# A semaphore per transpose slot, rows normalised half a stage earlier, and the last pass's rows turned ahead of most weights

**Profile.** How to read it: one execution, slowest core, us unless ns; L and a number is a source line. 1 busy time by engine, 2 the same in 40 slices (tenths; PEclk the granted TensorE clock), 3 DMA queues, 4 the chain that set the end, 5 groups by cost and what they waited for, 6 DMA issues and landing times.

```text
span 7656.4 us, 96574 instructions; the slowest of 8 cores (7617.2 to 7656.4 us)
## 1 busy us (share of the span) xinstructions
PE 7549.7 (99%) x34848; PEld 3415.4 (45%) x34848; DVE 2860.4 (37%) x4136; ACT 1474.7 (19%) x2003; POOL 463.2 (6%) x1004
## 2 busy tenths in 40 slices
PE   7999999999999999999999999999999999999999
PEld 3444444444444444444444444444444444444444
DVE  2323232333323232323224444325555555555222
ACT  1111111111111211111112333331111111111111
POOL 1201000000000000000000000110000000000000
PEclk9999999999999999999999999999999999999999
DMA  8565533333333333333335334422232322223632
GB/s 170 175 145 133 122 99 99 99 100 107 109 102 105 97 106 103 100 99 100 99 94 156 114 110 114 127 96 71 71 94 71 122 90 89 71 71 97 185 110 88
DMA packets 512143, 824.96 MB, mean 108 GB/s; under 512 B 299456, under 2 KB 299456, under 8 KB 505408
## 3 DMA queue, kind: packets, MB, share of 16 engines
q1 hardware_dynamic: 455392, 628.42, 28.4%
q0 software_dynamic: 56288, 190.37, 8.6%
HBM read 623.14 MB, written 170.13 MB: 104 GB/s over the span
## 4 chain that ended last, share of the span: by engine, by line
PE 95%; DMA 2%; SPq 1%; another core or an unknown queue 1%; issue 0%; DVE 0%; POOL 0%; ACT 0%; ACTq 0%; DVEq 0%; POOLq 0%
PE pq L822 23%; PE pq L734 19%; PE pq L711 18%; PE pq L717 18%; PE pq L770 12%; PE pq L802 1%; PE pq L791 1%; SPq L357 1%; PE pq L841 1%; PE pq L776 1%; DMA wdr<-ffn_w_down_tiles 1%; DMA xnT<-xn_tm 1%; DMA xm_ld<-xm_dram 0%; DMA u_ld<-u_dram 0%
## 5 line engine op out<-in xcount | busy, mean ns | idle before, releaser
L822 PE MATMUL pq<-p_sb,vring 128*128 128x512 bf16 x8192 | 1850.4, 379 | 6.7 <-DVE o_sb L993 3.7
L711 PE MATMUL pq<-xnT,wgu 128*128 128x512 bf16 x6144 | 1463.2, 381 | 49.1 <-ACT g_bf L1092 47.4
L717 PE MATMUL pq<-xnT,wgu 128*128 128x512 bf16 x6144 | 1455.9, 380 | 0.0
L734 PE MATMUL pq<-wdr,h_sb 128*128 128x512 bf16 x6144 | 1338.9, 379 | 11.5 <-DMA wdr<-ffn_w_down_tiles 10.1
L822 PEld LDWEIGHTS pq<-p_sb,vring 128*128 128x128 bf16 x8192 | 802.2, 98 | 976.4 <-issue 12.6
L879 DVE TENSOR_TENSOR h_sb<-g_bf,pq 128x512 bf16<-128x512 bf16 x768 | 528.0, 688 | 1895.8 <-PE pq L717 1808.4
L1092 ACT ACTIVATE g_bf<-pq 128x512 bf16<-128x512 f32 x768 | 458.0, 597 | 3211.3 <-PE pq L711 3211.3
L711 PEld LDWEIGHTS pq<-xnT,wgu 128*128 128x128 bf16 x6144 | 602.8, 98 | 782.3 <-issue 64.2
L993 DVE TENSOR_TENSOR o_sb<-o_sb,pq 128x512 f32<-128x512 f32 x960 | 659.3, 687 | 780.3 <-PE pq L822 780.3
L734 PEld LDWEIGHTS pq<-wdr,h_sb 128*128 128x128 bf16 x6144 | 601.7, 98 | 738.5 <-issue 15.6
L717 PEld LDWEIGHTS pq<-xnT,wgu 128*128 128x128 bf16 x6144 | 602.7, 98 | 730.5 <-issue 9.9
(11 more groups left out here) (87 smaller groups left out, 2547.8 us busy)
## 6 DMA issues: line engine op xcount, KB each, us to landing
wdr<-wdT_dram SPq DMA_DIRECT2D x186, 1024.0 KB, 10.1
vring<-v_dram SPq DMA_DIRECT2D x32, 4096.0 KB, 16.8
xt<-L_attn_x SPq DMA_DIRECT2D x128, 512.0 KB, 6.7
v_dram<-v_stg POOLq DMA_DIRECT2D x128, 512.0 KB, 3.1
x1a<-L_attn_x SPq DMA_DIRECT2D x124, 512.0 KB, 4.0
zn_dram<-zn_st POOLq DMA_DIRECT2D x128, 256.0 KB, 4.2
wdr_b<-wdT_dram SPq DMA_DIRECT2D x24, 1024.0 KB, 8.6
wgu<-ffn_w_gate_up_tiles POOLq DMA_DIRECT2D x12, 1024.0 KB, 35.3
```

Of the source, the lines that this page charges most:

```text
L711: ins = e.matmul(p_gate[idx % 2], wgu[:, cn, 0, fc], xT[:, fc], start=(fc == 0), stop=(fc == 7))
L717: ins = e.matmul(p_up[idx % 2], wgu[:, cn, 1, fc], xT[:, fc], start=(fc == 0), stop=(fc == 7))
L734: ins = e.matmul(pd[:, fh * 512:(fh + 1) * 512], P.buf.h_sb[:, slot, tau * 128:(tau + 1) * 128], P.buf.wdr[:, ci, fh * 512:(fh + 1) * 512] ...
L822: ins = e.matmul(pv_slot[m % 4], vring[vslot[G]][:, kt, ecn * 128:(ecn + 1) * 128], p_sb[:, G % 2, kt, qs * 512:(qs + 1) * 512], start=(kt ...
```

**Old kernel.**

| | us |
|---|---|
| median of 3 timed runs | 8612.22 |
| lowest and highest | 7683.07, 8646.74 |
| profiled execution, its own time | 7657.98 |
| span of its slowest core (fastest) | 7656.4 (7617.2) |
| TensorE busy | 7549.7 (99%) |
| VectorE, ScalarE, GpSimd busy | 2860.4 (37%), 1474.7 (19%), 463.2 (6%) |
| granted TensorE clock, eight cores | 0.994 to 0.997 |

**Task.**

```python
def ffn(x):                      # w_gate, w_up: 3072 x 1024, w_down: 1024 x 3072
    h = silu(x @ wg.T) * (x @ wu.T)
    return h @ wd.T

def attn(x):                     # on the layer-normed rows; E = 2048, S = 128
    u, v, z = split(silu(xn @ W_in + b_in), [E, 2 * E])
    q, k = z * gamma_q + beta_q, z * gamma_k + beta_k
    a = square(relu(q @ k.T / 16384))
    return x + (u * (a @ v)) @ W_out + b_out

x = x + 0.5 * ffn(layernorm(x))
x = x + attn(layernorm(x))
x = x + 0.5 * ffn(layernorm(x))
```

**Patch.** Five parts. The transposes count on a semaphore for each of the two slots. From stage 1 on, the next stage's tiles 0 and 1 are normalised at chunks 10 and 11 of half 0 (before: 1 and 3 of half 1) and turned before the sync queue loads half 1's down weights; tiles 2 and 3 at chunks 4 and 6 of half 1 (before: 5 and 7). In stage 0 the residual rows are copied on ScalarE, so that the next stage's rows are loaded once those copies are made and the seventh pair of gate and up weights is there; their statistics and normalisation come earlier, and GpSimd finishes them ahead of loading the second half of the down weights. GpSimd takes the first stage's statistics in turns with the first weight loads. In the last pass the first rows are turned ahead of most weight loads, and the statistics of its stage 1 come at chunks 5 to 8.

```diff
     def sp_ffn_x(e, P, s):
...
             if P.first and s == 1:
-                e.wait_ge(P.add, tau + 1)
+                e.wait_ge(s_x0r, tau + 1)
+                e.wait_ge(P.w_ld[6], 16)
...
-    def sp_ffn_xT(e, P, s):
-        for tau in range(4):
+    def sp_ffn_xT(e, P, s, lo, hi):
+        for tau in range(lo, hi):
             e.wait_ge(P.nrm, 4 * s + tau + 1)
             e.wait_ge(P.up, at(24 * (s - 1)))
             e.dma_start_transpose(
-                out=..., in_=P.buf.xn_tm[:, tau % 2]).then_inc(P.xT, 16)
+                out=..., in_=P.buf.xn_tm[:, tau % 2]).then_inc(P.xT[tau % 2], 16)
 
     def sp_ffn(e, P):
...
             sp_ffn_wd(e, P, s, 0)
             sp_ffn_xr(e, P, s)
+            if s + 1 < P.nst:
+                sp_ffn_xT(e, P, s + 1, 0, 2)
             sp_ffn_wd(e, P, s, 1)
             if s + 1 < P.nst:
-                sp_ffn_xT(e, P, s + 1)
+                sp_ffn_xT(e, P, s + 1, 2, 4)
...
     def sp_reload(e):
         sp_ffn_x(e, f2, 0)
-        for i in range(4):
+        for i in range(2):
+            sp_w2(e, i)
+        sp_ffn_xT(e, f2, 0, 0, 4)
+        for i in range(2, 4):
             sp_w2(e, i)
...
         sp_w2(e, 5)
-        sp_ffn_xT(e, f2, 0)
         e.wait_ge(s_y, 16)
...
     def pool_ffn1(e):
-        e.wait_ge(f1.x_ld[2], 16)
-        pool_gu(e, 0, 2)
-        pool_ln1_tiles(e)
+        pool_ln1_tile(e, 0)
+        pool_gu(e, 0, 1)
+        pool_ln1_tile(e, 1)
+        pool_gu(e, 1, 2)
+        pool_ln1_tile(e, 2)
+        pool_ln1_tile(e, 3)
         pool_gu(e, 2, 7)
         pool_wd(e, 0)
         pool_gu(e, 7, 12)
         pool_wd_store(e, 0)
+        pool_ln1(e, f1, 1)
         pool_wd(e, 1)
-        pool_ln1(e, f1, 1)
         pool_wd_store(e, 1)
...
-            if tq == 9:
+            if tq == 10:
                 pool_ln1(e, f2, 0)
...
     def dve_add(e, P, hidx):
-            res = P.buf.x1a[:, tau]
             if half == 0 and P.first and s == 0:
-                res = P.buf.xt[:, tau]
+                e.wait_ge(s_x0r, tau + 1)
...
     def dve_ffn(e, P):
                 dve_hid(e, P, hidx * 12 + ci)
+                if P.first and hidx == 1 and ci == 0:
+                    for tau in range(4):
+                        dve_bn1(e, P, 1, tau)
                 if ci == 0 and hidx > 0:
                     dve_add(e, P, hidx - 1)
-                if P.first and s == 0:
-                    if half == 1 and 2 <= ci <= 5:
-                        dve_bn1(e, P, 1, ci - 2)
+                if s == 0:
+                    if not P.first and half == 0 and 5 <= ci <= 8:
+                        dve_bn1(e, P, 1, ci - 5)
                 elif half == 0 and s + 1 < P.nst and ci in (1, 3, 5, 7):
                     dve_bn1(e, P, s + 1, ci // 2)
...
     def dve_tail(e, half):
-            if half == 1 and qt < 2:
-                dve_bn1(e, f2, 0, 2 * qt)
-                dve_bn1(e, f2, 0, 2 * qt + 1)
+            if half == 1 and 1 <= qt <= 2:
+                dve_bn1(e, f2, 0, 2 * qt - 2)
+                dve_bn1(e, f2, 0, 2 * qt - 1)
...
     def act_norm(e, P, s, tau):
         elif P.first:
             e.wait_ge(s_x0, 4)
-            e.wait_ge(P.xT, 64 * (s - 1) + 32 * (tau // 2))
+            e.wait_ge(P.xT[tau % 2], 32 * (s - 1) + 16 * (tau // 2))
         else:
-            e.wait_ge(P.xT, 64 * s + 32 * (tau // 2))
+            e.wait_ge(P.xT[tau % 2], 32 * s + 16 * (tau // 2))
...
+    def act_residual0(e, tau):
+        e.wait_ge(f1.x_ld[tau], 16)
+        e.activation(buf1.x1a[:, tau], buf1.xt[:, tau], AF.Identity).then_inc(s_x0r, 1)
...
     def act_ffn(e, P):
         if P.first:
+            act_residual0(e, 0)
             for tau in range(4):
                 act_norm(e, P, 0, tau)
+            for tau in range(1, 4):
+                act_residual0(e, tau)
...
                 if P.first and s == 0:
-                    if half == 1 and 6 <= ci <= 9:
-                        act_norm(e, P, 1, ci - 6)
-                elif half == 1 and s + 1 < P.nst and ci in (1, 3, 5, 7):
-                    act_norm(e, P, s + 1, ci // 2)
+                    if half == 1 and ci in (0, 1, 5, 7):
+                        act_norm(e, P, 1, (0, 1, 5, 7).index(ci))
+                elif s + 1 < P.nst:
+                    if half == 0 and ci >= 10:
+                        act_norm(e, P, s + 1, ci - 10)
+                    if half == 1 and ci in (4, 6):
+                        act_norm(e, P, s + 1, ci // 2)
```

More of the change, by code:

```diff
@@ L59, in __init__ @@
         self.nrm = sem(f"{tag}_nrm")
-        self.xT = sem(f"{tag}_xT")
+        self.xT = [sem(f"{tag}_xT{i}") for i in range(2)]
         self.gate = sem(f"{tag}_gate")
@@ L233, in build_nc @@
     s_x0c = sem("x0_copied")
+    s_x0r = sem("x0_residual")
     s_wd_st = sem("wd_st")
@@ L357, in sp_ffn_xT @@
             e.dma_start_transpose(
-                out=P.buf.xnT[s % 2][:, :, tau * 128:(tau + 1) * 128], in_=P.buf.xn_tm[:, tau % 2]).then_inc(P.xT, 16)
+                out=P.buf.xnT[s % 2][:, :, tau * 128:(tau + 1) * 128], in_=P.buf.xn_tm[:, tau % 2]).then_inc(P.xT[tau % 2], 16)
     def sp_ffn(e, P):
@@ L423, in sp_first_kv @@
         e.wait_ge(s_bn2, 8 * NST)
-        e.wait_ge(f1.xT, 64 * (NST - 1))
+        for i in range(2):
+            e.wait_ge(f1.xT[i], 32 * (NST - 1))
         for i in range(2):
@@ L549, in pool_wd_store, with pool_ln1_tile @@
                 in_=wdr[:, grp * 4:grp * 4 + 4]).then_inc(s_wd_st, 16)
[L551 to L560, removed]
+    def pool_ln1_tile(e, tau):
+        t, b = slice(tau, tau + 1), 4 * tau
+        e.wait_ge(f1.mv1, tau + 1)
+        e.tensor_scalar(ve1[:, t], mv1[:, tau, 1:2], EPS, None, ALU.add).then_inc(f1.pl1, 1)
+        e.tensor_scalar(nm1[:, t], mv1[:, tau, 0:1], -1.0, None, ALU.mult).then_inc(f1.pl1, 1)
+        e.wait_ge(f1.pl1, b + 2)
+        e.tensor_tensor(rs1[:, t], ve1[:, t], mhalf[:, t], ALU.pow).then_inc(f1.pl1, 1)
+        e.wait_ge(f1.pl1, b + 3)
+        e.tensor_tensor(nb1[:, t], nm1[:, t], rs1[:, t], ALU.mult).then_inc(f1.pl1, 1)
     def pool_ln1(e, P, s):
@@ L705, in pe_ffn_gu @@
             else:
-                e.wait_ge(P.xT, 64 * (s if P.first else s + 1))
+                for i in range(2):
+                    e.wait_ge(P.xT[i], 32 * (s if P.first else s + 1))
         if s == 0 and cn % 2 == 0:
@@ L894, in dve_add @@
             e.wait_ge(P.down, j + 1)
-            e.scalar_tensor_tensor(P.buf.x1a[:, tau], pd[:], 0.5 * DQ * DQ, res,
+            e.scalar_tensor_tensor(P.buf.x1a[:, tau], pd[:], 0.5 * DQ * DQ, P.buf.x1a[:, tau],
                                    ALU.mult, ALU.add).then_inc(P.add, 1)
```

**After the run.** The kernel now needs 0.74% less time.

| | before | after |
|---|---|---|
| runs with both dies undisturbed, us | 7640.87, 7650.69, 7677.75, 7683.07 | 7601.44, 7602.77, 7604.86, 7605.55, 7606.58 |
| ratio of these runs | | 0.9926, 95% interval [0.9904, 0.9948] |
| median of 14 runs, us | 8487.38 | 8160.45 |

The change makes the kernel 0.74% faster, some 57 us of 7660.

A forecast was written before the change was run, and what follows sets the result against it. TensorE, busy 99% of the span, was taken as the bound, only its stalls winnable. 39 + 12 + 0 = 51 us, less 8 for collisions, gave 43 us off 7683: predicted 7640 us, range 7598 to 7690.

The forecast's parts named there:

- The four waits in the stages: TensorE's four waits for ScalarE's silu output behind the first tile pair, 28.8 us, all expected to go.
- 10 more of slow matmuls: Behind each of those four waits matmuls run slow, about 2.5 us each; with the waits 29 + 10 = 39 us.
- The start: Stage 0: zero gain; down weights' wait may grow from 10.1 to 18 us, GpSimd's statistics still behind the third store.
- The last pass: Statistics move behind their rows' arrival: 8.5 us of waits, 2 of slow matmuls, perhaps half of 4.2; about 12 us.
- half of 4.2: Last pass: perhaps half of TensorE's 4.2 us wait for the turned rows goes.
- The 8 us taken off for new collisions: Allowance subtracted from the 51 us sum for new collisions, leaving 43 us.
- the strongest rival: Normalisation at chunks 10 and 11 waits on GpSimd's row stores, 2 us per stage; start loses 20: 7714 us; slower: 0.03.

**Why the prediction was right in the stages and missed elsewhere.**

**The main cause of the outcome.** The kernel is faster because from stage 1 on the first two tiles of the next stage are normalised and turned half a stage earlier. Before, while bulk stores and loads filled the DMA engines, a transpose needed up to 26.8 us to land (median 5.0, from 130 to 560 us), ScalarE stood in front of the third tile because its slot was still being turned, and TensorE stood behind ScalarE: four waits, 28.8 us on one core and 26.0 on another. After, a transpose took up to 40.1 us in the same stretch (median 9.7), and no such wait of TensorE is left, since the first tile's slot is wanted again only 38 us after its transpose is issued (chunk 10 of one half to chunk 4 of the next) and the second tile's 42 us after; the one of 40.1 us was a second tile's. With this part alone the kernel took 7611.6 us, against 7635.5 beside it on the same chip and 7601.3 for the whole change. The part also puts those transposes ahead of a half's down weights in the sync queue; whether that order alone would have done in some of the stages no run shows, but it did not make them fast, as the one of 40.1 us was issued 23 us ahead of those weights.

Of two stores of 6 MB each that GpSimd issued near 351 us in the kernel before, one landed at 373 and the other at 400 us, and three loads of 1 MB from the sync queue were in flight from 376 us. From 376 to 411 us the two queues held the 16 DMA engines for 47% and 48% of the time, the share from 379 to 406 us was 1.07 by the profile, full load, and the transpose issued at 379.8 us took 26.0 us. The Trainium skill, page DMA: Bandwidth & Descriptors, section Issuing engines are not separate DMA queues, says that DMAs begun by different engines run on the same 16 DMA engines and interleave; the trace agrees with that. The same page of the Trainium skill, in Why a DMA increments its semaphore by 16 and not by 1, advises a semaphore for each slot in flight because counts of two DMAs in flight mix; no run here shows such mixing.

**The four waits in the stages (forecast: gone, 29 us and 10 more of slow matmuls).** Right in mechanism and size. Between the second down product and the projections the whole change gained 38.9 us against one core of before and 33.6 us against another, for waits of 28.8 and 26.0 us: 1.9 to 2.5 us of slow matmuls behind each. Behind a wait of 8.4 us, at 408.6 us, eight matmuls took 3.57 us with a granted clock of 0.50, the lower of TensorE's two levels (1.2 GHz), the next eight 2.46 us, and then 1.89 us at the upper one (2.4 GHz).

**Which part of the change does it.** The prediction spoke of the slot and of the early tiles together and did not tell them apart. A semaphore per slot alone left 23.9 us in the four waits and took 7642.6 us against 7648.1; the tile waited for was itself late, so that the third normalisation began at 406.0 us in place of 406.7. In the start, where the third tile follows the first by only five chunks under full DMA load, it does count: without it the whole change took 7612.0 us and not 7601.3, and TensorE's wait there was 8.25 us and not 4.10.

**The start (forecast: zero; the wait for down weights 18 us, the first normalised tile near 129 us, TensorE standing from 118 to 131, the second down product near 167 against 168.7).** Measured: 16.4 us, 126.8 us, standing from 116 to 128.7, 170.8 us. The mechanism is as forecast and the term slightly worse than zero: a loss of 2.1 to 2.5 us, since the sum left out a second wait of 4.1 us for a transpose, and the slow matmuls behind it. That GpSimd's order held the normalisation back was shown: with the statistics ahead of the three stores it began at 80.8 us and the kernel took 7593.8 us. So the earlier row loads of the change had bought nothing there; they were ready near 80 us and lay until 123.6.

**The last pass (forecast: the 8.5 us go, with 2 of slow matmuls and half of 4.2: 12 us). This is the step of the mechanism that failed.** The prediction said that the statistics of the pass's second stage move behind the arrival of their rows, so that TensorE's wait for VectorE's product, 8.5 us, goes. The rows arrive later too: ten weight loads now stand between the transposes of the first rows and them, where six stood. Read against the core of before on which that wait was 13.1 us, they landed 33.4 us after the pass's first matmul and not 26.3. VectorE waited 11.4 us at chunk 5, and TensorE 6.0 us. On another core VectorE waited only 4.3 us, and TensorE did not wait for the product, so with rows as early as before the step would likely have held (an estimate: the 7.1 us between 33.4 and 26.3, taken off 11.4, leave 4.3). From the pass's first matmul on, only 5.6 to 6.7 us were gained. With the four row loads ahead of six of the weight loads the wait was gone and the kernel took 7596.1 us.

What made up for it was in the sum only as half of 4.2 us. The stretch from the first matmul of the projections to that of the last pass lost 12.2 us more on one core of before than on the slowest undisturbed core of after (4.2 of them in a wait of TensorE for turned rows and 3.3 in one for the residual rows' sum), and 1.4 us more on another. Over the eight cores of before it took 3042.1 to 3059.1 us, over four of after 3043.8 to 3046.9: the gain is that no core is far behind, and which core is slowest makes the time. With the last pass put back the same stretch took 3047.6 to 3054.1 us on four cores, and the kernel 7615.3 us, 14.0 more. So the 12 us of the forecast came nearly right from two errors that cancel, which is luck.

**The 8 us taken off for new collisions.** There were none in the stages: of TensorE's waits from 200 to 4090 us 1.4 us are left, which the kernel before has too. The wait that the strongest rival named did come: at chunk 10 ScalarE waited for GpSimd in 30 stages, 1.8 us at most and 37.9 us in all, and TensorE, two chunks ahead of it, did not notice. The rival that made the time 7714 us, 2 us in each of 31 stages, priced a wait of ScalarE as one of TensorE.

**The time (forecast: 43 us off the undisturbed 7683). This is the step that failed for the median.** Forecast: 7640 us, 43 us less than 7683; measured: 7601.4 to 7606.6 us, ratio 0.9926 against a forecast of 0.9944, which lies inside the interval. The undisturbed runs lie inside the range of 7598 to 7690, near its lower end. Two things put them there. The terms added up to 51 us and 8 were taken off without a row that asked for it; on the core that the sum was read from, 54.6 were gained. And 7683 was the slowest of four undisturbed runs that begin at 7641, so it was a poor base for an absolute time. The median of all 14 runs, 8160.45 us, the range does not hold at all, and there the step that failed is the base: the prediction took 43 us off 7683, the undisturbed time, as if that would be measured, though two of the three known runs of before lay above 8600. The median is set by how many runs had a die at a lower granted clock (9 of 14), of which the prediction had no term; why a die gets that clock stays open.

**What to carry to other kernels.**

A wait that comes and goes with other traffic is cured by distance, so give a transfer the longest time it has been seen to need (here 27 to 40 us, for medians of 5 to 10) between issue and use; finer counting helps only where the thing counted arrives in time. Before a load or a computation is moved ahead, look at what stands in front of its consumer in the other engines' orders: rows ready at 80 us gained nothing while GpSimd's stores held their statistics until 124 us, and statistics moved back by four chunks still waited when ten weight loads had moved ahead of their rows.

**What the runs showed of the hardware.**

A transpose from SBUF to SBUF of one tile (128 x 1024 bf16, 0.25 MB) took, from issue to landing between 130 and 560 us, a median of 5.0 us and at most 26.8 us before, and a median of 9.7 us and at most 40.1 us after; in the same stretch before, two stores of 6 MB each took 22.7 and 48.5 us. The cores of one run of the kernel before lay much further apart (7617.2 to 7656.4 us) than those of the kernel after (7591.5 to 7601.8 us on its undisturbed die). TensorE's silu waits summed to 34.9 us on the fastest core of before and 47.4 us on the slowest, and to 15.4 to 17.0 us on the four cores of after; so those waits are a part of the spread, as this core-by-core reading has it.

With all eight cores 99% busy on TensorE, a die had a mean granted clock of 0.997 over a whole run, or a lower one, 0.819 for the kernel before and 0.826 for the kernel after at the lowest.
